# An RWKV mixer pipelined over 32 rows: LoRA rows loaded once and doubled on chip, later loads, and a new order of work in a step

## The diff under test

- `hs`: the LoRA rows are loaded once, into 64 partitions, and ScalarE copies them to the other 64 late in the step before.
- SP issues the loads of `hp` after the level-2 scores of `mid` are filled, and those of `x` after its level-8 scores.
- TensorE: the miu product of S_W comes ahead of the transposes of `fin`, the gate product G2 moves from behind the output product WO to the place ahead of level 8 (the turn of the banks is changed to match), and the miu product of S_G moves ahead of WO.
- VectorE: level 4 ahead of the softmax of `fin`; the blend of S_G ahead of the output addition; h2's product ahead of level 64; the table rows and the states ahead of level 1.
- GpSimd: `ba` (for `nxt`) and `WoG` (for `mid`) are made a step ahead, behind the additions of `cur`.
- ScalarE: the copies of G2 go ahead of the Exp of `fin`, `xh` ahead of the copies of R, the squares of h2 ahead of the copies of KT, and the doubling of hs behind those.

```diff
-        lv = Banks(ctx, nc, 3, 3, [f"{job}{o}" for job in ("lv2_", "lv4_", "lv8_", "lv16_", "r32_", "G2", "r64_",
+        lv = Banks(ctx, nc, 3, 3, [f"{job}{o}" for job in ("lv2_", "lv4_", "G2", "lv8_", "lv16_", "r32_", "r64_",
                                                            "KT") for o in range(2)] + ["KV", "Y0", "Y1"], "lv",
...
@@ SP
-                for k in range(2):
-                    sp.dma_start(hs[2 * LR * k:2 * LR * (k + 1), :, :], src).then_inc(H_in.sem, 16)
+                sp.dma_start(hs[0:2 * LR, :, :], src).then_inc(H_in.sem, 16)
...
                 if nxt:
+                    if mid:
+                        lv.wait_filled(sp, mid, "lv2_1")
                     need(sp, x5_done, nxt, back=2)
...
                 if mid:
+                    lv.wait_filled(sp, mid, "lv8_1")
                     tl.wait_drained(sp, mid, "WO1", back=2)
...
@@ TensorE
-                    need(pe, H_in, row)
+                    need(pe, twice_done, row)
...
             def step(nxt, cur, mid, old, fin):
+                if cur:
+                    miu(cur, S_W)
                 if fin:
                     need(pe, tok_done, fin)
...
-                if cur:
-                    miu(cur, S_W)
                 if old:
...
                     miu(cur, S_V)
+                if mid:
+                    pj.wait_drained(pe, mid, "G1b")
+                    for g in range(2):
+                        lv.wait_free(pe, mid, f"G2{g}")
...
+                    for g in range(2):
+                        lv.fill(last[g], f"G2{g}")
                 if mid:
                     need(pe, upd_done, mid, 3)
...
+                if cur:
+                    miu(cur, S_G)
                 if old:
                     need(pe, gn_done, old)
                     need(pe, wog_done, old)
...
-                if cur:
-                    miu(cur, S_G)
-                if mid:
-                    pj.wait_drained(pe, mid, "G1b")
...
@@ VectorE
                     blend(cur, S_K)
+                if mid:
+                    lv.wait_filled(dve, mid, "lv4_1")
+                    double(mid, 4)
+                    merge(mid, "lv4_", 3)
                 if fin:
                     late = after(fin)
...
                     double(mid, 32)
+                if cur:
+                    blend(cur, S_G)
                 if old:
                     need_dma(dve, x_in, old)
...
                                                    op0=ALU.mult, op1=ALU.mult).then_inc(off_done.sem, 1)
+                if old:
+                    need(dve, xh_done, old)
+                    need(dve, tok_done, old, back=1)
+                    nc.vector.tensor_tensor(h2[:, :, :], xh[:, :, :], mb[:, old.odd, CB:CB + 1, :].to_broadcast([P, NC, C]),
+                                            ALU.mult).then_inc(h2a_done.sem, 1)
                 if mid:
                     lv.wait_filled(dve, mid, "r64_1")
...
                     nc.vector.tensor_scalar(msr[:, :], ms[:, :], 1.0 / C, RMS_EPS, ALU.mult, ALU.add)\
                       .then_inc(msr_done.sem, 1)
+                if old:
+                    need(dve, rr_done, old)
+                    need_dma(dve, tbl_out, old, back=2)
+                    for q in range(NC):
+                        last = nc.vector.scalar_tensor_tensor(out=tbl[:, old.odd, q, 0:C], in0=h2[:, q, :],
+                                                              scalar=rr[:, q:q + 1], in1=nw[:, :],
+                                                              op0=ALU.mult, op1=ALU.mult)
+                    last.then_inc(tok_done.sem, 1)
                 if mid:
                     lv.wait_filled(dve, mid, "KV")
...
                     lv.drain(last, "KV")
...
+                if cur:
+                    pj.wait_filled(dve, cur, "lv1_1")
+                    double(cur, 1)
+                    need(dve, acc_zero, cur)
+                    merge(cur, "lv1_", 1)
...
@@ GpSimd
                     add(cur, S_G)
+                if nxt:
+                    need_dma(pool, h_in, nxt)
+                    pj.wait_drained(pool, nxt, "miu41", back=1)
+                    for c in range(CT):
+                        last = nc.gpsimd.tensor_tensor(ba[:, c, :], hp[:, nxt.odd, c, 0:T], hp[:, nxt.odd, c, 1:T + 1],
+                                                       ALU.subtract)
+                    last.then_inc(ba_done.sem, 1)
                 if old:
                     need(pool, h2a_done, old)
...
+                if mid:
+                    need_dma(pool, x_in, mid)
+                    tl.wait_filled(pool, mid, "WO1", back=1)
+                    nc.gpsimd.tensor_tensor(WoG[:, :, :], Wo[:, :, :], mb[:, mid.odd, GA:GA + 1, :].to_broadcast([P, CT, C]),
+                                            ALU.mult).then_inc(wog_done.sem, 1)
+                if old:
                     need(pool, msr_done, old)
...
@@ ScalarE
                     pj.drain(nc.scalar.activation(tw[:, :], pj.tile("tdA")[:, 0:T // 2], ACT.Tanh), "tdA")
+                if mid:
+                    need(act, gn_done, mid, back=2)
+                    for g in range(2):
+                        lv.wait_filled(act, mid, f"G2{g}")
...
                     last.then_inc(xh_done.sem, 1)
+                if cur:
+                    pj.wait_filled(act, cur, "lv1_1", back=1)
+                    for c in range(CT):
+                        pj.wait_filled(act, cur, f"R{c}")
...
                     last.then_inc(ms_done.sem, 1)
+                if mid:
+                    for c in range(CT):
+                        lv.wait_filled(act, mid, f"KT{c}")
...
+                if nxt:
+                    need(act, H_in, nxt)
+                    nc.scalar.activation(hs[2 * LR:P, :, :].bitcast(F32R), hs[0:2 * LR, :, :], ACT.Copy)\
+                      .then_inc(twice_done.sem, 1)
```

More of the change, by code:

```diff
@@ L618, in mixer @@
         h_in = [sig(f"mx_h_in{k}") for k in range(2)]
-        H_in = sig("mx_H_in", 2, 16)
+        H_in, twice_done = sig("mx_H_in", 1, 16), sig("twice_done")
         x_in = [sig(f"mx_x_in{k}", 2) for k in range(2)]
@@ L662, in load_h @@
                 src = dram["loT"].rearrange("h k (s b r) -> b (h k) s r", s=NS, b=NB)[row.n]
-                for k in range(2):
-                    sp.dma_start(hs[2 * LR * k:2 * LR * (k + 1), :, :], src).then_inc(H_in.sem, 16)
+                sp.dma_start(hs[0:2 * LR, :, :], src).then_inc(H_in.sem, 16)
             def step(nxt, cur, mid, old, fin):
                 if nxt:
+                    if mid:
+                        lv.wait_filled(sp, mid, "lv2_1")
                     need(sp, x5_done, nxt, back=2)
+                    settle(sp, keep)
                     sp.dma_start(hp[:, nxt.odd, :, 1:T + 1], dram["hT"][nxt.n].rearrange("(c p) t -> p c t", p=P))\
@@ L807, in step @@
                     miu(cur, S_V)
+                if mid:
[4 more added lines that the diff above has]
+                        for g in range(2):
+                            nc.tensor.matmul(lv.tile(f"G2{g}")[:, c * (T // 2):(c + 1) * (T // 2)], Wg2[:, c * P:(c + 1) * P],
+                                             tg[:, mid.odd, g * (T // 2):(g + 1) * (T // 2)], start=(c == 0), stop=False,
+                                             skip_group_check=True)
+                    last = [None, None]
+                    for c in range(CT):
+                        for g in range(2):
+                            rows = slice(HD * g, HD * g + HD)
+                            last[g] = nc.tensor.matmul(lv.tile(f"G2{g}")[:, c * (T // 2):(c + 1) * (T // 2)],
+                                                       Wg2b[rows, c * P:(c + 1) * P], tgb[rows, mid.odd, :], start=False,
+                                                       stop=True, skip_group_check=True)
+                    for g in range(2):
+                        lv.fill(last[g], f"G2{g}")
                 if mid:
@@ L1086, in step @@
                     tl.pass_over(None, dve, old, "LG")
[L1088 to L1091, removed]
                 if cur:
@@ L1167, in step @@
                     nc.vector.tensor_scalar_add(var[:, :], mv[:, :, 1], LN_EPS).then_inc(var_done.sem, 1)
-                if cur:
-                    blend(cur, S_G)
                 if old:
@@ L1180, in step @@
                 if old:
[L1181 to L1193, removed]
                     need(dve, ms_done, old)
@@ L1246, in step @@
                     nc.gpsimd.memset(acc[:, cur.odd, :, :], 0.0).then_inc(acc_zero.sem, 1)
[L1247 to L1259, removed]
                 if cur:
@@ L1307, in step @@
                     pj.drain(nc.scalar.activation(tw[:, :], pj.tile("tdA")[:, 0:T // 2], ACT.Tanh), "tdA")
+                if mid:
+                    need(act, gn_done, mid, back=2)
+                    for g in range(2):
+                        lv.wait_filled(act, mid, f"G2{g}")
+                        lv.drain(nc.scalar.activation(gT[:, mid.odd, :, g * (T // 2):(g + 1) * (T // 2)],
```

(17 more changed lines are left out.)

## The computation

```python
    b_a = x_last - x                       # x shifted by one token, minus x
    xx = x + b_a * miu_x
    h = jnp.tanh(xx @ A).reshape(5, B * T, 32)            # the LoRA rows
    miu = jnp.einsum('smk,skc->smc', h, Bp).reshape(5, B, T, C) + lam
    x5 = x[None] + b_a[None] * miu
    w_in, k_in, v_in, r_in, g_in = (x5[0], x5[1], x5[2], x5[3], x5[4])
    w = td_miu + jnp.tanh(w_in @ tdA) @ tdB
    k = k_in @ Wk.T * jnp.exp(jnp.minimum(w, 0.0))
    v = v_in @ Wv.T
    r = r_in @ Wr.T
    g = jnp.tanh(g_in @ Wg1) @ Wg2                        # the gate product
    y = wkv6(r, k, v, w, u)                # S <- S * exp(w) + k v, y = r (S + u k v)
    ...                                    # norm of y over each head: yn
    attn = yn * g @ Wo.T
...
    x = x + ga * attn
    h = layernorm(x) * (1 + cb) + sb
    ...                                    # RMS norm of h, router, softmax, experts
```

## The kernel as it stood

| what | value |
|---|---|
| time, median of 3 runs | 3316.1 us (3306.98 to 3316.47) |
| profiled execution | 3313.79 us, span 3312.0 us |
| busy share of the span | PE 76%, DVE 69%, POOL 40%, ACT 32% |
| mean granted TensorE clock | 0.877 of full speed |
| one step of the mixer, 1506.10 to 1561.04 us | 54.94 us: PE busy 44.19, DVE 43.88, ACT 23.20, POOL 22.06 |
| hs loads | 64 of 640 KB, 7.9 us from issue to landing |

### One profiled run, no edit

One profiled execution on the slowest core, in us unless ns is written; L12 is line 12 of the kernel. 1 busy time (PEld: TensorE's weight loads), 2 busy tenths in 40 slices (PEclk: granted clock), 3 DMA queues, 4 the chain that ended last, 5 costly groups with the idle time before them and its releaser, 6 DMA issues. The chain is left out here.

```text
span 3312.0 us, 89071 instructions
## 1 busy us (share of the span) xinstructions
PE 2522.7 (76%) x36484; PEld 1888.4 (57%) x36484; DVE 2276.7 (69%) x4283; ACT 1059.8 (32%) x2083; POOL 1328.9 (40%) x1008
## 2 busy tenths in 40 slices
PE   5563588888887878887888888751139999999998
PEld 2221355555555555555555555541128888888887
DVE  5543467787777777787767777647736868777785
ACT  4452143434343434434343434320011212122121
POOL 3555333433333343334333333210025565655555
PEclk8777798899998999899998989865569999999999
DMA  5777332323232323223232323111074453544443
GB/s 154 218 214 219 99 91 64 104 64 104 64 104 57 98 70 83 84 71 97 64 104 64 104 57 91 47 46 9 13 101 102 97 116 85 115 100 111 98 100 52
DMA packets 232543, 309.12 MB, mean 93 GB/s; under 512 B 50992, under 2 KB 170752, under 8 KB 230048
## 3 DMA queue, kind: packets, MB, share of 16 engines
q1 hardware_dynamic: 203552, 252.71, 28.2%
q0 software_dynamic: 28672, 51.46, 8.0%
HBM read 186.48 MB, written 107.15 MB: 89 GB/s over the span
## 5 line engine op out<-in xcount | busy, mean ns | idle before, releaser
L1237 POOL TENSOR_TENSOR x<-tt,hpm 128x512 f32<-128x512 f32 x320 | 383.3, 1219 | 594.3 <-DVE tt L1020 552.7
L1863 ACT ACTIVATE logits<-xb,b 128x512 f32<-128x512 f32 x256 | 167.4, 687 | 644.2 <-PE xb L1722 504.2
L131 POOL TENSOR_TENSOR w_low<-w,w_high 128x2048 fp32r<-128x2048 f32 x32 | 156.2, 4881 | 473.3 <-DVE w_high L127 473.3
L1058 DVE TENSOR_TENSOR KG<-KG,full 128x512 f32<-128x512 f32 x192 | 169.3, 882 | 197.5 <-PE lv L755 98.6
L1739 PE MATMUL xb<-w_high,h_high 128*128 128x256 f32 x1024 | 292.5, 286 | 0.0
L1739 PE MATMUL xb<-w_high,h_low 128*128 128x256 f32 x1024 | 290.0, 283 | 0.0
L1739 PE MATMUL xb<-w_low,h_high 128*128 128x256 f32 x1024 | 289.9, 283 | 0.0
L1020 DVE SCALAR_TENSOR_TENSOR tt<-pj,col,bam 128x512 f32<-128x512 f32 x320 | 224.8, 743 | 78.3 <-PE pj L718 68.8
L755 PEld LDWEIGHTS lv<-RF,KG 64*32 64x32 f32 x16384 | 163.7, 114 | 162.6 <-issue 161.6
L755 PE MATMUL lv<-RF,KG 64*32 64x32 f32 x16384 | 182.0, 212 | 89.9 <-DVE accm L1046 50.4
L1898 POOL DMA_INDIRECT out_dram<-out_rows,token x128 | 220.1, 1720 | 63.3 <-issue 37.2
(11 more groups left out here) (241 smaller groups left out, 5871.3 us busy)
## 6 DMA issues: line engine op xcount, KB each, us to landing
hs<-scratch_loT SPq DMA_DIRECT2D x64, 640.0 KB, 7.9
scratch_table<-tbl SPq DMA_DIRECT2D x32, 544.0 KB, 3.3
x<-in_x_dram SPq DMA_DIRECT2D x32, 512.0 KB, 5.3
scratch_hT<-hp SPq DMA_DIRECT2D x32, 512.0 KB, 5.9
hpm<-scratch_hT SPq DMA_DIRECT2D x32, 512.0 KB, 6.2
xm_in<-in_x_dram SPq DMA_DIRECT2D x32, 512.0 KB, 6.9
mb<-scratch_mod SPq DMA_DIRECT2D x32, 512.0 KB, 4.3
scratch_table<-mb SPq DMA_DIRECT2D x32, 512.0 KB, 5.3
```

Source lines behind the costliest of these rows:

```text
L131: return eng.tensor_tensor(out.bitcast(F32R), src, high, ALU.subtract)
L1058: nc.vector.tensor_tensor(K4[:, :, 0, :], K4[:, :, 0, :], f2[:, :, 1:2].to_broadcast([P, n, L]), ALU.mult)
L1237: nc.gpsimd.tensor_tensor(x5[:, slot, c, :], tt[:, (2 * s + c) % T_RING, :], hp[:, row.odd, c, 1:T + 1], ALU.add).then_inc(x5_done.sem, 1)
L1863: xb.drain(nc.scalar.activation(h_raw[:, f // 2 % 2, f % 2, :], xb.tile(f"H{g}{f}")[:, 0:TB], ACT.Gelu, bias=b1[:, mid.odd, f:f + 1]), f"H ...
```

## On the chip

Run time went up by 3.4%.

The kernel became slower: 3426.05 us, median of 4 runs (3415.62 to 3435.74), against 3316.28 us before (3306.98 to 3320.26); the ratio is 1.0335, 95% interval 1.0297 to 1.0372. The profiled execution has a span of 3433.9 us, 121.9 us more than before.

A forecast was written before the change was run, and what follows sets the result against it. VectorE was taken as nearest to a limit, 43.9 of 54.9 us busy a mixer step; 2.1 us saved less 1.5 lost gave 0.6 in each of 32 steps, about 20 us: forecast 3295 us, 8 in 10 within 3215 to 3375.

The forecast's parts named there:

- Level 8, lost 1.5 us forecast: Gate product ahead of level 8's scores: VectorE waits 2.8 us later, about 1.3 given back, so 1.5 lost a step.
- The give-back: At level 8, less collision of VectorE with GpSimd's adds was to return about 1.3 us a step.
- End of the step, 2.1 us saved forecast: From var to the next step's first blend: about 19.5 us instead of 21.6, so 2.1 us saved.
- The chain: Step's end: rstd, off, xh, ScalarE's copies, squares, about 11 us until msr; then rr, table rows about 2, states, level 1.
- The loads off the path: Halved LoRA load and later loads lie off VectorE's path; ScalarE's added copy falls where it is idle.
- The slower side that the prediction named: No give-back at level 8, only 1 us saved around msr: each step 1.8 us longer, 3374 us; slower had chance 0.36.

## Afterwards

### Why the prediction was wrong

The prediction was 3295 us, slightly faster, by a sum of 2.1 us saved at the end of each step and 1.5 us lost at level 8. The kernel took 3426.05 us against 3316.28. **The main cause is the gate product in front of level 8's scores:** with its matmuls and copies alone put back, the changed kernel took 3337.06 us, so 89 of the 110 us are its own; with it alone moved, the kernel before took 3378.2 us, 63 more. A step of the mixer grew by 3.7 us: 3.1 at level 8 and behind it, 1.6 ahead of level 2, less 1.0 at its end. All three terms were off.

1. **Level 8, lost 1.5 us forecast: the mechanism was right, the term too small.** The last of the gate product's PSUM banks comes free in level 4's merge on VectorE, and level 8's scores wait for the product and for ScalarE's copy of one of its banks, while VectorE has only the softmax and one blend to do. In the mean of 25 steps the product starts 0.9 us behind the start of the merge, where the sum had it start at once, and lasts 3.5 us, where the sum had 3.0; the copy takes 0.7 and the scores 1.35. From the merge to level 8's doubling that is 6.5 us instead of 2.5 in the kernel before: 4.0 later, where 2.8 was forecast. In every second step a stall inside level 4's scores and the product of S_V hold the gate product until 1.2 us behind the merge's start; in 7 of the 25 steps the product took 4.3 to 4.7 us at a mean granted clock of 0.63 to 0.68, most of it at the lower of the clock's two levels (1.2 and 2.4 GHz), where at full clock it took 3.0. Behind the same wait of 2.02 us for level 4's merge it took 4.67 us in one step and 3.03 in another. The give-back came nearly as forecast (1.3 us): beside no GpSimd addition level 8's doubling takes 1.43 us instead of 2.66. But 0.4 us were lost again between levels 16 and 32, where the fourth blend's product stalls on issue in every second step. From level 2's doubling to level 8's (the softmax changed sides of level 4, so both stretches count) a step took 13.89 us instead of 9.98, and behind level 8 0.8 came back: net 3.1 us a step, twice the forecast.

2. **End of the step, 2.1 us saved forecast: 1.0 was measured.** From var, the variance of the output's norm, to the next step's first blend the sum had 19.5 us, and the mean step took 22.07. That 1.0 was saved at all is owed to the base: the prediction read 21.6 us from one step, and the mean step of the kernel before takes 23.09. The chain came as forecast up to the table rows: msr, the mean square of the RMS norm, came 11.2 us after var (11 forecast), four table rows in 1.67 us (2 forecast) once GpSimd's ba and WoG no longer ran beside them. Two things were not in the sum. First, h2's product, moved ahead of level 64, releases GpSimd's addition of h2 earlier, which now meets level 64's doubling. The timeline of the kernel after:

```profile
1506.72 0.68 DVE L1062 TENSOR_TENSOR KG<-KG,full 128x512 f32<-128x512 f32 x1
...
1506.88 2.73 POOL L1277 TENSOR_TENSOR h<-h,mb 128x1024 f32<-128x1024 f32 x1 [1.16 <-DVE h L1182]
...
1507.33 2.83 DVE L1063 TENSOR_TENSOR RF<-RF,full 128x512 f32<-128x512 f32 x1
...
1509.57 1.71 POOL L1283 TENSOR_TENSOR WoG<-Wo,mb 128x512 f32<-128x512 f32 x1
...
1510.08 1.23 DVE L1064 TENSOR_TENSOR full<-full 128x8 f32<-128x8 f32 x1
...
1511.36 1.54 PE L936 MATMUL lv<-ident,KG 128*128 128x128 f32 x6 [2.94 <-DVE full L1064]
...
1515.79 0.29 DVE L1207 COPY S<-lv 128x128 f32<-128x128 f32 x1 [1.35 <-PE lv L951]
```

The product that takes 0.68 us alone takes 2.83 beside GpSimd's addition, and the doubling 4.6 us in all instead of 1.4; the transposes of the keys wait for it, and the states on VectorE wait for the products behind those (64.2 us over the mixer). The Trainium skill, "SBUF — State Buffer", section "Who interferes with whom", says that a VectorE instruction with two SBUF inputs contends with a GpSimd instruction that reads SBUF; the 2.83 us agree. Second, the next step's first matmuls, now first on TensorE as well, are late in every second step:

```profile
1461.00 0.44 DVE L1050 COPY_PREDICATED accm<-mask,pj 128x256 f32<-128x256 int32 x1
1462.21 0.73 PE L722 MATMUL pj<-hs,BpK 128*128 128x512 f32 x2 [2.50 <-issue]
...
1462.84 1.41 DVE L1024 SCALAR_TENSOR_TENSOR tt<-pj,col,bam 128x512 f32<-128x512 f32 x2 [1.40 <-PE pj L722]
```

Every step that opens a turn of the two-step loop has this stall, with 1.4 us of VectorE's time in it here; in the kernel before TensorE waited at that place for the table rows anyway.

3. **A term that was left out: from the first blend to level 2 another 1.6 us pass.** The blend's product now goes ahead of the transposes of the table rows on TensorE, and behind these come ScalarE's copy, the sums of squares (SS) and level 2's scores. Part of one step before and of one after:

```profile
1507.46 4.25 DVE L1216 SCALAR_TENSOR_TENSOR tbl<-h,rr,nw 128x256 f32<-128x256 f32 x4
...
1511.84 1.09 PE L767 MATMUL tl<-ident,tbl 128*128 128x128 f32 x8 [2.72 <-DVE tbl L1216]
...
1513.29 1.41 DVE L1020 SCALAR_TENSOR_TENSOR tt<-pj,col,bam 128x512 f32<-128x512 f32 x2 [1.59 <-PE pj L718]
...
1515.67 1.50 DVE L1058 TENSOR_TENSOR KG<-KG,full 128x512 f32<-128x512 f32 x1 [0.97 <-PE lv L755]
```

```profile
1512.77 1.67 DVE L1198 SCALAR_TENSOR_TENSOR tbl<-h,rr,nw 128x256 f32<-128x256 f32 x4 [1.23 <-POOL rr L1287]
...
1519.91 0.50 PE L722 MATMUL pj<-hs,BpK 128*128 128x512 f32 x1 [0.61 <-DVE accm L1050]
...
1520.25 1.04 PE L773 MATMUL tl<-ident,tbl 128*128 128x128 f32 x8
...
1520.68 1.40 DVE L1024 SCALAR_TENSOR_TENSOR tt<-pj,col,bam 128x512 f32<-128x512 f32 x2
...
1521.72 1.06 PE L785 MATMUL tl<-ysq,sel 128*32 128x256 f32 x8 [0.43 <-ACT xnT L1302]
...
1522.70 1.14 PE L759 MATMUL lv<-RF,KG 64*32 64x32 f32 x110
...
1525.67 0.30 PE L759 MATMUL lv<-RF,KG 64*32 64x32 f32 x18 [1.83 <-issue]
...
1526.11 0.69 DVE L1062 TENSOR_TENSOR KG<-KG,full 128x512 f32<-128x512 f32 x1 [4.02 <-PE lv L759]
```

The table rows are done 7 us earlier in the step, but TensorE transposes them only behind the blend's product, which waits for level 1's merge here and stalls on issue where a turn of the loop opens. In the mean step the transposes start 0.25 us ahead of the blend instead of 1.7, and from them to level 2's doubling it is 5.1 us in both kernels. So the 1.0 us saved and the 1.6 lost belong together: from var to level 2's doubling a step takes 26.93 us instead of 26.34. The stalls inside level 2's scores, in every second step, were in the kernel before too, though fewer (8 with 10.0 us in all, now 13 with 22.2); they are not the cause, as the steps without them lose as much (2.84 to 4.40 us). The prediction had no term for this stretch.

4. **The loads off the path: nothing seen against it.** hs moves half as many bytes (32 loads instead of 64) and ScalarE's copy takes 2.34 us where it was idle; between 560 and 2010 us no engine waits for that copy or for a load, by the view of waits.

The slower side that the prediction named, with no give-back at level 8 and only 1 us saved around msr, had the second half right and the first wrong, and at 3374 us it too fell short.

The parts other than the gate product cost 22 us together: with the gate product put back the kernel took 3337.06 us, and the kernel before 3314.78 in the same session. How those divide between level 64's collision, the stall at the loop's turn and the place of the transposes was read from timelines and not run apart.

### What to carry to other kernels

Before a job is moved ahead of a step that another engine waits for, add up its whole time on the shared engine, its wait for a buffer and its drain, and set them against what the waiting engine still has to do: here 0.9 us of waiting, 3.5 us of matmuls and a copy of 0.7 stood against 2.3 us of cover. Measure a saving at the step that the next engine waits for: here the blend came earlier and level 2 did not. Work of GpSimd that is moved out of VectorE's way lands beside some other VectorE work, so look up what stands at the new place. A run that leaves work out also moves the instructions behind it: where an engine stalls on issue, keep the instructions and shrink them, and still look up where the stalls fall in each run before its time is read as a price.

### What the runs showed of the hardware

TensorE stalled on nothing but issue at fixed places of its program, for 1.5 to 2.7 us at a time in the steady steps of the changed kernel: inside level 2's scores with 18 of 128 matmuls to go (13 times, 22.2 us) and inside level 4's with 38 to go (11 times, 24.9 us). With eight of the gate product's matmuls made tiny but kept, and one semaphore instruction more, only level 2's stall was left of the two, with 20 to go (13 times, 22.0 us). With the eight left out it stalled in level 8 with 20 to go (13 times, 31.9 us), in level 16 with 40 to go (13 times, 22.6 us) and in level 2 with 20 to go (12 times, 11.3 us). The time went from 3374.86 to 3490.56 us, from 1.0192 to 1.0522 of the kernel before, for 0.41 us of work a step.

The Trainium skill, "Runtime: NRT & Kernel Launch", section "Instruction fetch mechanics", says that instructions are fetched in blocks of 16 KiB (256 instructions), the next while the current one runs, mostly hidden, and that a taken branch to a target outside the present two blocks stalls. The profile shows 285 packets of 4.67 MB on the instruction queue, 16.4 KB each, and the stall of 2.5 to 3.0 us at the loop's turn fits the second half. From the stall in level 2 to the one in level 4 the changed kernel runs 126 matmuls and about as many weight loads, near one such block. That the stalls inside the levels are block fetches is a reading that fits their places; no run isolated the fetch, and if it is right, "mostly hidden" doesn't hold where matmuls last about 0.01 us.
